# Second experts of a two-layer block on 8 cores: router weight and b2 applied once per expert behind the down products, weight rows spread over the partitions by DMA

## The chip, the cores and the metric

The kernel runs on 8 cores of one Trainium2 chip, each with 16 of the 128 sequences (1,024 tokens of 128 channels). The cores run the same program and exchange nothing. The metric is the device time of the slowest core in microseconds (us). TensorE multiplies matrices and transposes, VectorE (DVE) and ScalarE (ACT) work elementwise, GpSimd (POOL) too, SyncE (SP) issues DMAs.

## The reference, cut to what matters

The block adds four branches to x one after another: attention, experts, attention, experts. The change concerns the last, `_L1_ffn_ref`, called on the layer norm of x, and multiplied by tanh(g_ffn[1]):

```python
router_logits = jnp.einsum('bth,eh->bte', x, router_w)
topk_values, topk_indices = jax.lax.top_k(router_logits, 2)
topk_weights = jax.nn.softmax(topk_values, axis=-1)
h1 = jnp.einsum('bth,efh->btef', x, w1) + b1
h1 = jax.nn.gelu(h1, approximate=False)
expert_outputs = jnp.einsum('btef,ehf->bteh', h1, w2) + b2
topk_expert_outputs = jnp.take_along_axis(expert_outputs, topk_indices[..., None], axis=2)
mixed_output = jnp.sum(topk_expert_outputs * topk_weights[..., None], axis=2)
```

There are 8 experts with 512 hidden channels each, and every token has a weight for two of them. The kernel computes all 8 for every token, with a weight of 0 for six.

## The kernel before

`build` runs four blocks in turn: `attention_0`, `experts_0`, `attention_1`, `experts_1`. A block begins when every engine has ended the one before. Within a block the order on each engine is that in which the code is written, and semaphores tie the engines together.

**The layout.** In `experts_1` channels lie on the 128 partitions and tokens along the row. The core's 1,024 tokens are two groups, n = 0 and 1, of 512. The hidden channels of the 8 experts are 32 chunks of 128, four per expert: chunk q belongs to expert q // 4 and has r = q % 4. A step is g = 32 n + q, so there are 64. An f32 product is made of three fp32r products: high part by high part, high by low, low by high. A high part is a rounded copy, a low part is what is left: the value minus its high part.

**One step before.** TensorE makes the three up products of step g into one of four PSUM banks (lines 1566 to 1568), and the three down products of step g - 6 (`LAG`), all into one bank, `out_sum` (1539 to 1541). ScalarE writes `active`, the gelu of the up product (1611). VectorE multiplies it by the expert's router weight of each token (1644), which TensorE has spread over all partitions into the bank `spread`, once an expert, by a product with a column of ones and zeros (1548). The product of both is `hidden`. For r < 3 ScalarE makes its high part two steps later (1600), and POOL its low part (1515). For r = 3 VectorE makes both itself (1647, 1649). Both parts lie in a ring of 8 (`RING`). TensorE's down products of a step wait for its low part. The bias b2, times the weights, is two products more at the start of a group (1533, 1534). At the end of a group ScalarE copies `out_sum` into `yT` (1593), TensorE transposes it (1523), VectorE adds it to x with the gate as a factor (1631), and SyncE stores it (1505).

**Who waits.** TensorE's up product waits for the gelu of four steps before, since it takes over its bank; the gelu waits for `hidden` of four steps before. VectorE's product of a step with r < 3 waits for POOL's low part of an earlier step, since it takes over the row of `hidden`.

**The router.** The weights of group 0 are computed in the last part of `attention_1` and laid out at the start of `experts_1`. Those of group 1 are computed in between the steps of group 0, on VectorE: normalisation after steps 2 to 6, the low part of zT after step 13, comparison and ranking after steps 16 to 18, the weights after step 23, their two parts (`split_weights`) after step 24. TensorE transposes z after step 12, makes the logits after step 16, and transposes the weights' parts after step 27 (`turn_weights`). ScalarE keeps them in `weightsT` (`keep_weights`).

## Time and profile before

| | us |
|---|---|
| median of 3 plain runs | 435.34 |
| lowest and highest of them | 432.2, 436.65 |
| profiled run | 433.07 |
| its span on core 2, the slowest | 431.2 |
| spans of the other cores | 417.7 to 424.0 |
| busy on core 2: TensorE, VectorE, ScalarE, POOL | 373.9, 314.9, 231.2, 191.7 |

The span runs from the first to the last instruction of a core. Times in a row of the trace are counted from the span's start. TensorE's matmuls overlap, so the duration of one is longer than the time between two. "PEclk" is TensorE's granted clock as a share of 2.4 GHz; it has two levels, 1.00 and 0.50, and a value between them is a mean over the stretch. PE is TensorE, PEld its weight loading, DVE VectorE, ACT ScalarE, POOL GpSimd.

### The profile page before, as it was taken

To read this page: it belongs to the slowest core of one execution; us is meant where nothing else is said; L and a number is where in the kernel's file an instruction comes from. 1 tells how busy PE (TensorE), PEld (TensorE's weight loads), DVE (VectorE), ACT (ScalarE), POOL (GpSimd) and SP (SyncE) were. 2 spreads that over 40 slices of the span, in tenths; PEclk is the share of its full clock that TensorE was granted. 3 is DMA by queue.
4 is the path that set the end of the run, shared out by engine and by line. 5 is a ranking of instruction groups with operands and counts; after the bars stand their busy time and mean duration, and the time that the engine had idled before them with its cause. 6 is when DMAs were issued, how large, how long until landed. Compare 5 with 4: busy or idle time off the path is not lost. (4 is left out here: it accounts for less than half of the span.)

```text
span 431.2 us, 6166 instructions; the slowest of 8 cores (417.7 to 431.2 us)
## 1 busy us (share of the span) xinstructions
PE 373.9 (87%) x2142; PEld 306.1 (71%) x2142; DVE 314.9 (73%) x591; ACT 231.2 (54%) x398; POOL 191.7 (44%) x151
## 2 busy tenths in 40 slices
PE   2567889659999998999899999899898897999995
PEld 1455667447776786869699899699675675878873
DVE  4529478886778578347768767736968989999994
ACT  3463875724564644652744827411565665777662
POOL 4026164532445554330645508213415564676563
PEclk9978898787999999999999999757999999999998
DMA  4950111000000000003030201100000000000000
GB/s 151 202 173 21 43 62 62 0 2 0 2 0 1 2 0 0 2 3 96 0 99 2 65 36 41 57 0 2 0 2 0 0 2 1 0 2 24 1 2 24
DMA packets 5007, 12.76 MB, mean 30 GB/s; under 512 B 1632, under 2 KB 2288, under 8 KB 4720
## 3 DMA queue, kind: packets, MB, share of 16 engines
q1 hardware_dynamic: 3392, 8.10, 6.7%
q0 software_dynamic: 1152, 4.19, 3.2%
q8 instruction: 17, 0.28, 0.3%
q10 hardware_dynamic: 432, 0.07, 0.1%
q14 instruction: 14, 0.11, 0.1%
HBM read 11.84 MB, written 0.52 MB: 29 GB/s over the span
## 5 line engine op out<-in xcount | busy, mean ns | idle before, releaser
L1515 POOL TENSOR_TENSOR e_hidden_lo<-e_hidden,e_hidden_hi 128x512 fp32r<-128x512 f32 x48 | 63.6, 1350 | 53.9 <-ACT e_hidden_hi L1600 53.8
L947 POOL TENSOR_TENSOR e_hidden_lo<-e_hidden,e_hidden_hi 128x512 fp32r<-128x512 f32 x32 | 41.6, 1301 | 56.5 <-ACT e_hidden_hi L960 56.3
L1611 ACT ACTIVATE e_active<-e_up,b_sb 128x512 f32<-128x512 f32 x64 | 43.1, 682 | 6.2 <-PE e_up L1568 5.8
L1600 ACT ACTIVATE e_hidden_hi<-e_hidden 128x512 fp32r<-128x512 f32 x48 | 30.0, 627 | 28.8 <-DVE e_hidden L1644 28.8
L1644 DVE TENSOR_TENSOR e_hidden<-e_spread,e_active 128x512 f32<-128x512 f32 x64 | 41.6, 685 | 4.6 <-issue 2.9
L1027 DVE TENSOR_TENSOR e_raised<-e_up,e_gated 128x512 f32<-128x512 f32 (+1 forms) x34 | 23.4, 688 | 25.7 <-PE e_up L873 19.4
L1164 POOL TENSOR_TENSOR a_probs<-a_probs,a_rden 128x512 f32<-128x512 f32 x16 | 17.2, 1097 | 54.5 <-DVE a_rden L1221 54.5
L1375 PEld LDWEIGHTS a_scores<-ctxT_sb,fa_g 128*128 128x128 f32 x256 | 37.9, 227 | 0.9
L1375 PE MATMUL a_scores<-ctxT_sb,fa_g 128*128 128x64 f32 x256 | 36.7, 307 | 0.0
L970 ACT ACTIVATE e_gated<-e_gate 128x512 f32<-128x512 f32 (+1 forms) x34 | 20.2, 594 | 25.4 <-PE e_gate L873 25.4
L960 ACT ACTIVATE e_hidden_hi<-e_hidden 128x512 fp32r<-128x512 f32 x34 | 21.3, 628 | 19.8 <-DVE e_hidden L1009 19.5
L449 POOL TENSOR_TENSOR a_probs<-a_probs,a_rden 128x1024 f32<-128x1024 f32 x8 | 15.2, 1902 | 33.0 <-DVE a_rden L509 33.0
L1325 ACT ACTIVATE a_probs<-a_probs 128x1024 f32<-128x1024 f32 x8 | 8.5, 1058 | 34.1 <-DVE a_probs L1214 34.1
L1566 PE MATMUL e_up<-zT_hi,w_hi 128*128 128x512 f32 x64 | 25.7, 402 | 0.9 <-PEq L1104 0.9
L1568 PE MATMUL e_up<-zT_hi,w_lo 128*128 128x512 f32 x64 | 25.2, 393 | 0.0
L1567 PE MATMUL e_up<-zT_lo,w_hi 128*128 128x512 f32 x64 | 25.1, 392 | 0.0
L1649 DVE TENSOR_TENSOR e_hidden_lo<-e_hidden,e_hidden_hi 128x512 fp32r<-128x512 f32 x16 | 23.2, 1448 | 1.2
L723 PE MATMUL a_scores<-a_kz,a_qm 128*128 128x256 f32 x64 | 20.5, 478 | 3.2 <-ACT a_qm L601 3.2
L1009 DVE TENSOR_TENSOR e_hidden<-e_spread,e_raised 128x512 f32<-128x512 f32 x32 | 21.7, 679 | 0.0
L1647 DVE CAST e_hidden_hi<-e_hidden 128x512 fp32r<-128x512 f32 x16 | 20.3, 1270 | 1.5
L1212 DVE TENSOR_REDUCE a_top<-a_scores 128x16 f32<-128x1024 f32 x8 | 9.7, 1216 | 15.3 <-PE a_scores L1375 15.2
L723 PEld LDWEIGHTS a_scores<-a_kz,a_qm 128*128 128x128 f32 x64 | 14.9, 244 | 6.5 <-ACT a_qm L601 3.9
(297 smaller groups left out, 1122.4 us busy)
## 6 DMA issues: line engine op xcount, KB each, us to landing
a_staging<-in_w_moe POOLq DMA_DIRECT2D x8, 512.0 KB, 4.0
a_staging<-in_w_moe SPq DMA_DIRECT2D x5, 640.0 KB, 3.8
fa_g<-in_wq SPq DMA_DIRECT2D x1, 512.0 KB, 9.8
fa_g<-in_wk SPq DMA_DIRECT2D x1, 512.0 KB, 11.6
fa_g<-in_wv SPq DMA_DIRECT2D x1, 512.0 KB, 13.3
fa_g<-in_wo SPq DMA_DIRECT2D x1, 512.0 KB, 14.7
ctx_sb<-in_ctx SPq DMA_DIRECT2D x1, 512.0 KB, 12.5
out<-x_sb SPq DMA_DIRECT2D x2, 256.0 KB, 2.0
```

The lines of the kernel that those rows point to most:

```text
L723: last = pe.matmul(scores[:, t, half, :, b, :], q, kz[:, 2 * t + b, :, :], start=True, stop=True)
L947: pool.tensor_tensor(hidden_lo[:, g % RING, :], hidden[:, g % RING, :], hidden_hi[:, g % RING, :].bitcast(F32), ALU.subtract).then_inc(hid ...
L1027: dve.tensor_tensor(raised[0:m, g % 2, :], up[0:m, g % 2, :], gated[0:m, g % 2, :], ALU.mult).then_inc(raised_ready, 1)
L1375: last = pe.matmul(scores[:, t, r, b, :], fa.g[:, r, 2 * t + b, :, :].rearrange("p h i -> p (h i)"), s.ctxT[:, at:at + S], start=False, st ...
L1515: pool.tensor_tensor(hidden_lo[:, q % RING, :], hidden[:, r, :], hidden_hi[:, q % RING, :].bitcast(F32), ALU.subtract).then_inc(lo_by_pool, 1)
L1566: pe.matmul(up[:, q % 4, :], w_hi, z_hi, start=True, stop=False)
L1567: pe.matmul(up[:, q % 4, :], w_hi, z_lo, start=False, stop=False)
L1568: pe.matmul(up[:, q % 4, :], w_lo, z_hi, start=False, stop=True).then_inc(up_mm, 1)
L1600: act.activation(hidden_hi[:, q % RING, :], hidden[:, q % 4, :], ACT.Copy, bias=0.0).then_inc(hi_ready, 1)
L1611: act.activation(active[:, q % 4, :], up[:, q % 4, :], ACT.Gelu, bias=s.b1[:, q:q + 1]).then_inc(active_ready, 1)
L1644: dve.tensor_tensor(hidden[:, r, :], spread[:, e % 2, :], active[:, r, :], ALU.mult).then_inc(hidden_ready, 1)
L1649: dve.tensor_tensor(hidden_lo[:, q % RING, :], hidden[:, r, :], hidden_hi[:, q % RING, :].bitcast(F32), ALU.subtract).then_inc(lo_by_vecto ...
```

## The change

The router weight and b2 are applied behind the down products, once an expert, and no longer to the hidden values.

- TensorE: the down products of one expert go into a bank of their own, `out_e`, of which there are two. The 16 products that spread weights and the 4 with b2 are left out. The first down product of an expert waits until the combine of the expert two before has read its bank.
- ScalarE: the high part is made from `active`, one step behind the gelu instead of two. The copy into `yT` is left out.
- VectorE: for each step it subtracts the high part from `active` (`low`), for r = 3 behind its own cast. Twice an expert's product is left: behind step 4 k + 9 it combines expert k: (out_e + b2) times the spread weights (`combine`), and adds it to `total`.
- POOL has no part in this block.
- SyncE: the weights, transposed to 8 rows of 512, are stored in HBM, and each row is read back into all 128 partitions, 8 DMAs of 256 KB a group, into the tile `fa.g` of the attention, which is free by then.
- The weights are no longer split into parts; b2 is loaded as 128 x 8 and no longer split by POOL; four POOL instructions of the start fall away.

The diff, cut to its core:

```diff
+        self.weights = ctx.enter_context(nc.sbuf_tensor("f1_weights", [P, 4, E1], F32))
+        self.weights_rows = ctx.enter_context(nc.sbuf_tensor("f1_weights_rows", [E1, 512], F32))
+        self.rows = nc.dram_tensor("f1_rows", (GROUPS, E1, 512), F32, kind="Internal").ap()
+        self.weights_stored = ctx.enter_context(nc.semaphore("f1_weights_stored"))
...
 
     def weigh_two(self, dve, n):
         dve.wait_ge(self.tanh_out, n + 1)
-        dve.scalar_tensor_tensor(out=self.shifted[:, :, :], in0=self.shifted[:, :, :], scalar=1.0, in1=self.s.rank.sel[:, :, :],
-                                 op0=ALU.add, op1=ALU.mult)
-        dve.drain()
+        if n > 0:
+            dve.wait_ge(self.weights_mm, n)
+        dve.scalar_tensor_tensor(out=self.weights[:, :, :], in0=self.shifted[:, :, :], scalar=1.0, in1=self.s.rank.sel[:, :, :],
+                                 op0=ALU.add, op1=ALU.mult).then_inc(self.parts_ready, 1)
+
+    def turn_weights(self, pe, n, bank):
+        pe.wait_ge(self.parts_ready, n + 1)
+        for t in range(4):
+            last = pe.transpose(bank[0:E1, t * P:(t + 1) * P], self.weights[:, t, :], self.s.ident[:, :])
+        last.then_inc(self.weights_mm, 1)
+
+    def keep_weights(self, act, n, bank):
+        act.wait_ge(self.weights_mm, n + 1)
+        if n > 0:
+            act.wait_ge(self.weights_stored, 16 * n)
+        act.activation(self.weights_rows[:, :], bank[0:E1, :], ACT.Copy, bias=0.0).then_inc(self.weights_ready, 1)
+
+    def store_weights(self, sp, n):
+        sp.wait_ge(self.weights_ready, n + 1)
+        sp.dma_start(self.rows[n], self.weights_rows[:, :]).then_inc(self.weights_stored, 16)
+        sp.wait_ge(self.weights_stored, 16 * (n + 1))
...
-                rows = slice(0, 2 * E1)
-                pool.tensor_copy(s.b2_hi[rows, :], s.b2[:, :])
-                pool.drain()
-                pool.tensor_tensor(s.b2_lo[rows, :], s.b2[:, :], s.b2_hi[rows, :].bitcast(F32), ALU.subtract)
...
+        active = sb("active", [P, 4, 512])
+        part, total = sb("part", [P, 2, 512]), sb("total", [P, N, 512])
         hidden_hi, hidden_lo = sb("hidden_hi", [P, RING, 512], F32R), sb("hidden_lo", [P, RING, 512], F32R)
-        yT = sb("yT", [P, 512])
-
-        up, spread = ps("up", [P, 4, 512]), ps("spread", [P, 2, 512])
-        out_sum, turned = ps("out_sum", [P, 512]), s.late
-
-        up_mm, active_ready, spread_mm, hidden_ready = sem("up_mm"), sem("active_ready"), sem("spread_mm"), sem("hidden_ready")
-        hi_ready, lo_by_pool, lo_by_vector, down_mm = sem("hi_ready"), sem("lo_by_pool"), sem("lo_by_vector"), sem("down_mm")
-        yT_ready, y_mm, x_new, stored = sem("yT_ready"), sem("y_mm"), sem("x_new"), sem("stored")
+        attended_T = sb("attended_T", [P, 2 * P])
+
+        up, out_e = ps("up", [P, 4, 512]), ps("out_e", [P, 2, 512])
+        turned = s.late
+        spread = s.fa.g[:, :, :, :, :].rearrange("p c b h i -> p c (b h i)")
...
+            for n in range(N):
+                f1.store_weights(sp, n)
+                for e in range(E1):
+                    if n > 0:
+                        sp.wait_ge(combined, e + 1)
+                    sp.dma_start(spread[:, e, :], f1.rows[n, e].partition_broadcast(P)).then_inc(landed[e], 16)
...
-            def down_product(n, q):
-                e, r = q // 4, q % 4
+            def down_product(g):
+                q, k, r = g % C, g // 4, g % 4
                 w_hi, w_lo = s.w2_of(q)
-                hi, lo = hidden_hi[:, q % RING, :], hidden_lo[:, q % RING, :]
-                if q == 0:
-                    if n > 0:
-                        pe.wait_ge(yT_ready, n)
-                    pe.matmul(out_sum[:, :], s.b2_hi[:, :], s.weightsT[:, n, :], start=True, stop=False)
-                    pe.matmul(out_sum[:, :], s.b2_lo[:, :], s.weightsT[:, n, :], start=False, stop=False)
-                if r < 3:
-                    pe.wait_ge(lo_by_pool, 24 * n + 3 * e + r + 1)
-                else:
-                    pe.wait_ge(lo_by_vector, 8 * n + e + 1)
-                pe.matmul(out_sum[:, :], w_hi, hi, start=False, stop=False)
-                pe.matmul(out_sum[:, :], w_hi, lo, start=False, stop=False)
-                pe.matmul(out_sum[:, :], w_lo, hi, start=False, stop=(q == C - 1)).then_inc(down_mm, 1)
-
-            def spread_weights(n, q):
-                if q == 0:
-                    pe.wait_ge(f1.weights_ready, n + 1)
-                if C * n + q > 4:
-                    pe.wait_ge(hidden_ready, C * n + q - 4)
-                pe.matmul(spread[:, q // 4 % 2, :], s.pick1[:, q // 4:q // 4 + 1].broadcast_to([P, P]),
-                          s.weightsT[:, n, :], start=True, stop=True).then_inc(spread_mm, 1)
+                hi, lo = hidden_hi[:, g % RING, :], hidden_lo[:, g % RING, :]
+                if r == 0 and k > 1:
+                    pe.wait_ge(combined, k - 1)
+                pe.wait_ge(lo_ready, g + 1)
+                pe.matmul(out_e[:, k % 2, :], w_hi, hi, start=(r == 0), stop=False)
+                pe.matmul(out_e[:, k % 2, :], w_hi, lo, start=False, stop=False)
+                pe.matmul(out_e[:, k % 2, :], w_lo, hi, start=False, stop=(r == 3)).then_inc(down_mm, 1)
...
-            def keep_y(n):
-                act.wait_ge(down_mm, C * (n + 1))
-                act.activation(yT[:, :], out_sum[:, :], ACT.Copy, bias=0.0).then_inc(yT_ready, 1)
-
-            def hidden_high(n, q):
-                if q % 4 < 3:
-                    act.wait_ge(hidden_ready, C * n + q + 1)
-                    if C * n + q - 7 > 0:
-                        act.wait_ge(down_mm, C * n + q - 7)
-                    act.activation(hidden_hi[:, q % RING, :], hidden[:, q % 4, :], ACT.Copy, bias=0.0).then_inc(hi_ready, 1)
-
-            act.activation(yT[:, 0:2 * P], attended, ACT.Identity, bias=s.b_out[:, 0:1]).then_inc(attended_T_ready, 1)
+            def high(g):
+                if g % 4 < 3:
+                    act.wait_ge(active_ready, g + 1)
+                    if g >= RING:
+                        act.wait_ge(down_mm, g - RING + 1)
+                    act.activation(hidden_hi[:, g % RING, :], active[:, g % 4, :], ACT.Copy, bias=0.0).then_inc(hi_ready, 1)
...
-            def finish_hidden(n, q):
-                e, r = q // 4, q % 4
-                dve.wait_ge(active_ready, C * n + q + 1)
-                dve.wait_ge(spread_mm, 8 * n + e + 1)
-                if r < 3:
-                    if 24 * n + 3 * e + r - 2 > 0:
-                        dve.wait_ge(lo_by_pool, 24 * n + 3 * e + r - 2)
+            def low(g):
+                hi, lo = hidden_hi[:, g % RING, :], hidden_lo[:, g % RING, :]
+                if g % 4 < 3:
+                    dve.wait_ge(hi_ready, 3 * (g // 4) + g % 4 + 1)
                 else:
-                    if C * n + q - 7 > 0:
-                        dve.wait_ge(down_mm, C * n + q - 7)
-                dve.tensor_tensor(hidden[:, r, :], spread[:, e % 2, :], active[:, r, :], ALU.mult).then_inc(hidden_ready, 1)
-                if r == 3:
+                    dve.wait_ge(active_ready, g + 1)
+                    if g >= RING:
+                        dve.wait_ge(down_mm, g - RING + 1)
+                    dve.tensor_copy(hi, active[:, g % 4, :])
                     dve.drain()
-                    dve.tensor_copy(hidden_hi[:, q % RING, :], hidden[:, r, :])
+                dve.tensor_tensor(lo, active[:, g % 4, :], hi.bitcast(F32), ALU.subtract).then_inc(lo_ready, 1)
+
+            def combine(k):
+                n, e = k // E1, k % E1
+                dve.wait_ge(landed[e], 16 * (n + 1))
+                dve.wait_ge(down_mm, 4 * k + 4)
+                dve.scalar_tensor_tensor(out=part[:, k % 2, :] if e else total[:, n, :], in0=out_e[:, k % 2, :], scalar=s.b2[:, e:e + 1],
+                                         in1=spread[:, e, :], op0=ALU.add, op1=ALU.mult).then_inc(combined, 1)
+                if e:
                     dve.drain()
-                    dve.tensor_tensor(hidden_lo[:, q % RING, :], hidden[:, r, :], hidden_hi[:, q % RING, :].bitcast(F32),
-                                      ALU.subtract).then_inc(lo_by_vector, 1)
-                    dve.drain()
+                    add = dve.tensor_tensor(total[:, n, :], total[:, n, :], part[:, k % 2, :], ALU.add)
+                    if e == E1 - 1:
+                        add.then_inc(total_ready, 1)
...
             for n in range(N):
                 for q in range(C):
-                    finish_hidden(n, q)
+                    g = C * n + q
+                    low(g)
+                    if g % 4 == 1 and g > 8:
+                        combine(g // 4 - 2)
```

What stands now on the engines. VectorE, before, from the middle of group 0 in `experts_1` (e_hidden is the product, e_hidden_hi and e_hidden_lo its parts, f_shifted the router's):

```order
L282 TENSOR_TENSOR f_shifted<-f_logit,f_middle 128x32
L1644 TENSOR_TENSOR e_hidden<-e_spread,e_active 128x512
L1647 CAST e_hidden_hi<-e_hidden 128x512
L1649 TENSOR_TENSOR e_hidden_lo<-e_hidden,e_hidden_hi 128x512
L1644 TENSOR_TENSOR e_hidden<-e_spread,e_active 128x512 x4
L1647 CAST e_hidden_hi<-e_hidden 128x512
L1649 TENSOR_TENSOR e_hidden_lo<-e_hidden,e_hidden_hi 128x512
L291 SCALAR_TENSOR_TENSOR f_shifted<-f_shifted,rank_sel 128x32
L1644 TENSOR_TENSOR e_hidden<-e_spread,e_active 128x512
```

The same place now (e_part is one expert's weighted output, e_total the sum, fa_g the tile with the spread weights):

```order
L286 TENSOR_TENSOR f_shifted<-f_logit,f_middle 128x32
L1630 CAST e_hidden_hi<-e_active 128x512
L1632 TENSOR_TENSOR e_hidden_lo<-e_active,e_hidden_hi 128x512 x3
L1638 SCALAR_TENSOR_TENSOR e_part<-e_out_e,b_sb,fa_g 128x512
L1642 TENSOR_TENSOR e_total<-e_total,e_part 128x512
L1632 TENSOR_TENSOR e_hidden_lo<-e_active,e_hidden_hi 128x512
L1630 CAST e_hidden_hi<-e_active 128x512
L1632 TENSOR_TENSOR e_hidden_lo<-e_active,e_hidden_hi 128x512
L297 SCALAR_TENSOR_TENSOR f_weights<-f_shifted,rank_sel 128x32
L1632 TENSOR_TENSOR e_hidden_lo<-e_active,e_hidden_hi 128x512 x2
```

The four products of an expert are gone, each step has a subtraction, and one combine with its sum stands in each expert's four steps.

TensorE, before, at step 38 and behind it, where group 1's down products begin (b_hi and b_lo are the parts of b2, pick the column of ones and zeros):

```order
L1533 MATMUL e_out_sum<-weightsT,b_hi 128x512
L1534 MATMUL e_out_sum<-weightsT,b_lo 128x512
L1539 MATMUL e_out_sum<-e_hidden_hi,w_hi 128x512
L1540 MATMUL e_out_sum<-e_hidden_lo,w_hi 128x512
L1541 MATMUL e_out_sum<-e_hidden_hi,w_lo 128x512
L1566 MATMUL e_up<-zT_hi,w_hi 128x512
L1567 MATMUL e_up<-zT_lo,w_hi 128x512
L1568 MATMUL e_up<-zT_hi,w_lo 128x512
L1539 MATMUL e_out_sum<-e_hidden_hi,w_hi 128x512
L1540 MATMUL e_out_sum<-e_hidden_lo,w_hi 128x512
L1541 MATMUL e_out_sum<-e_hidden_hi,w_lo 128x512
L1548 MATMUL e_spread<-weightsT,pick 128x512
```

The same place now:

```order
L1564 MATMUL e_up<-zT_hi,w_hi 128x512
L1565 MATMUL e_up<-zT_lo,w_hi 128x512
L1566 MATMUL e_up<-zT_hi,w_lo 128x512
L1547 MATMUL e_out_e<-e_hidden_hi,w_hi 128x512
L1548 MATMUL e_out_e<-e_hidden_lo,w_hi 128x512
L1549 MATMUL e_out_e<-e_hidden_hi,w_lo 128x512
L1564 MATMUL e_up<-zT_hi,w_hi 128x512
L1565 MATMUL e_up<-zT_lo,w_hi 128x512
L1566 MATMUL e_up<-zT_hi,w_lo 128x512
```

The two bias products and the product into e_spread are gone, and nothing else stands in their place.

SyncE, before, in `experts_1`:

```order
L1505 DMA out<-x_sb 128x512 x2
```

And now (f_weights_rows is the tile of 8 rows, f_rows its copy in HBM):

```order
L314 DMA f_rows<-f_weights_rows 8x512
L1526 DMA fa_g<-f_rows 128x512 x8
L314 DMA f_rows<-f_weights_rows 8x512
L1526 DMA fa_g<-f_rows 128x512 x8
L1529 DMA out<-x_sb 128x512 x2
```

Two stores and sixteen broadcasts have come in front of the stores of x.

## Rows read from the trace of the kernel before

**Rows 1.** Cores: span, mean granted TensorE clock.

```profile
core 2: 431.2 us, clock 0.937
...
core 7: 424.0 us, clock 0.958
```

**Rows 2.** Windows, core 2: length, busy PE PEld DVE ACT POOL, PEclk, DMA.

```profile
275.00:295.00 20.00, 19.58 (x88) 19.00 (x88) 10.45 (x20) 3.69 (x7) 2.04 (x2) 0.51 0.07 24
317.00:370.00 53.00, 46.12 (x202) 34.96 (x203) 46.23 (x82) 33.54 (x58) 27.83 (x21) 1.00 0.00 1
370.00:417.00 47.00, 47.00 (x206) 37.81 (x205) 43.85 (x48) 32.79 (x56) 30.45 (x24) 1.00 0.02 7
```

**Rows 3.** Timeline: start, duration, engine, line, tiles, [idle before].

```profile
316.99 0.47 PE L1566 MATMUL e_up<-zT_hi,w_hi 128*128 128x512 f32 x1 [0.92 <-PEq L1104]
...
365.52 0.39 PE L1566 MATMUL e_up<-zT_hi,w_hi 128*128 128x512 f32 x1
...
417.19 0.40 PE L1566 MATMUL e_up<-zT_hi,w_hi 128*128 128x512 f32 x1
...
427.38 0.65 PE L1523 MATMUL late<-ident_sb,e_yT 128*128 128x128 f32 x4 [0.69 <-ACT e_yT L1593]
428.07 0.75 DVE L1631 SCALAR_TENSOR_TENSOR x_sb<-late,gates_sb,x_sb 128x512 f32<-128x512 f32 x1 [3.00 <-PE late L1523]
```

**Rows 4.** Timeline, one expert: the spread products, the products on VectorE.

```profile
400.70 2.66 DVE L1644 TENSOR_TENSOR e_hidden<-e_spread,e_active 128x512 f32<-128x512 f32 x4 [0.19 <-issue]
...
401.20 0.39 PE L1548 MATMUL e_spread<-weightsT,pick 128*128 128x512 f32 x1
...
406.86 2.66 DVE L1644 TENSOR_TENSOR e_hidden<-e_spread,e_active 128x512 f32<-128x512 f32 x4 [0.19 <-issue]
406.99 0.39 PE L1548 MATMUL e_spread<-weightsT,pick 128*128 128x512 f32 x1
```

**Rows 5.** Groups by line, 330 to 431.2: busy, mean, idle before.

```profile
L1515 POOL TENSOR_TENSOR e_hidden_lo<-e_hidden,e_hidden_hi 128x512 fp32r<-128x512 f32 x45 | 59.8, 1354 | 38.6 <-ACT e_hidden_hi L1600 38.5
L1644 DVE TENSOR_TENSOR e_hidden<-e_spread,e_active 128x512 f32<-128x512 f32 x59 | 38.3, 685 | 4.1 <-issue 2.6 <-ACT e_active L1611 0.6 <-POOL e_hidden_lo L1515 0.2
L1611 ACT ACTIVATE e_active<-e_up,b_sb 128x512 f32<-128x512 f32 x56 | 37.8, 682 | 5.0 <-PE e_up L1568 4.7
L1600 ACT ACTIVATE e_hidden_hi<-e_hidden 128x512 fp32r<-128x512 f32 x44 | 27.5, 627 | 25.1 <-DVE e_hidden L1644 25.1
L1649 DVE TENSOR_TENSOR e_hidden_lo<-e_hidden,e_hidden_hi 128x512 fp32r<-128x512 f32 x15 | 22.5, 1499 | 1.1
```

**Rows 6.** Timeline: cast and subtraction in and outside a pause of POOL.

```profile
355.94 0.43 DVE L1647 CAST e_hidden_hi<-e_hidden 128x512 fp32r<-128x512 f32 x1
...
356.44 0.69 DVE L1649 TENSOR_TENSOR e_hidden_lo<-e_hidden,e_hidden_hi 128x512 fp32r<-128x512 f32 x1
...
402.13 3.98 POOL L1515 TENSOR_TENSOR e_hidden_lo<-e_hidden,e_hidden_hi 128x512 fp32r<-128x512 f32 x3 [2.17 <-ACT e_hidden_hi L1600]
...
403.45 1.52 DVE L1647 CAST e_hidden_hi<-e_hidden 128x512 fp32r<-128x512 f32 x1
...
405.04 1.62 DVE L1649 TENSOR_TENSOR e_hidden_lo<-e_hidden,e_hidden_hi 128x512 fp32r<-128x512 f32 x1
```

**Rows 7.** Waits, 330 to 431.2: total, times, longest.

```profile
PEld e_out_sum L1539 <- POOL e_hidden_lo L1515: 6.3, 8, 2.2
```

**Rows 8.** Windows of lines 1644, 1647 and 1649 alone: busy on VectorE.

```profile
317.00:370.00 53.00, 18.47 (x29) 1.00 0.00 1
...
317.00:370.00 53.00, 7.17 (x7) 1.00 0.00 1
...
317.00:370.00 53.00, 8.56 (x7) 1.00 0.00 1
```

**Rows 9.** DMA issues: queue, size, us to landing.

```profile
a_staging<-in_w_moe POOLq DMA_DIRECT2D x8, 512.0 KB, 4.0
...
out<-x_sb SPq DMA_DIRECT2D x2, 256.0 KB, 2.0
```

More of the change, by code:

```diff
@@ L1678, in _ @@
                             f1.weigh_two(dve, 1)
-                        if q == 24:
-                            f1.split_weights(dve, 1, f1.shifted[:, :, :])
                     elif q == 12:
                         update(0)
+            for k in range(2 * E1 - 2, 2 * E1):
+                combine(k)
             update(N - 1)
```

50 lines of the change are left out of this document (17 added, 33 removed).

## Prediction

> **What bounds the kernel now.** I read the cores first. Core 2 ends last, at 431.2 us; core 7 is next at 424.0 [rows 1]. Between 275 and 295 us core 2 ran at a granted clock of 0.51, so at the lower level (1.2 GHz) nearly throughout [rows 2]. That is in the second attention, which the change does not touch, so I carry those microseconds along. The profiled run took 433.07 us, 1.9 more than the span; the median of the three plain runs is 435.34, another 2.3 more.
>
> The second experts' stage runs from the first up product to the last update of x. Its first up product starts at 316.99, the up product of step 28 at 365.52, the 64th and last at 417.19, the last update at 428.07 [rows 3]. So there are 48.5 us for steps 0 to 27, 51.7 for steps 28 to 63, and 10.9 of tail: 111.1 in all.
>
> In the second half TensorE is busy for all of 47.00 us, at clock 1.00; in the first 53 us it is busy for 46.1 only [rows 2]. Two e_spread products, which come once in 25 products, start at 401.20 and 406.99: 5.79 us, or 0.232 us a product [rows 4]. (A matmul's mean of 0.4 us is no price, since matmuls overlap.) VectorE takes 6.16 us for the same expert, 400.70 to 406.86 [rows 4]. It is therefore no faster than TensorE, with nothing left for the routing work of token group 1, which the first half adds.
>
> What makes VectorE slow is in the groups by line: the subtraction on it costs 1499 ns in the mean, where the product of the same shape costs 685 ns; POOL's subtractions take 1354 ns each [rows 5]. Two places tell why. POOL runs from 402.13 for 3.98 us, and the cast and the subtraction beside and behind it take 1.52 and 1.62. At 355.94, in a pause of POOL, the same two take 0.43 and 0.69 [rows 6]. The longest waits of TensorE in the stage end on POOL's e_hidden_lo, 6.3 us in eight of them [rows 7].
>
> **TensorE.** Removed are 16 e_spread and 4 bias products, and nothing is added: 6 products a step are left, 64 x 6 = 384. Where TensorE is full, its time is the count times 0.232. Steps 28 to 63: 35 steps x 6 x 0.232 = 48.7, and 0.6 for the four transposes of group 0's sum, together 49.3 against 51.7: **2.4 us less**.
>
> Steps 0 to 27: 28 up and 22 down groups are 150 products, 34.8 us. To them come transposes and logits: about 2.7 us, an estimate from 0.65 for the four transposes in the tail [rows 3] and the number of the small products. That is 37.5, if nothing waits. Whether VectorE lets it run so must be worked out.
>
> **VectorE, per expert.** The new order is four subtractions, one cast, one combine and, from expert 1 on, one sum. Subtraction 0.69 and cast 0.43 from the place where POOL pauses; the combine reads PSUM, one value per partition and a row tile, as the update of x does, 0.75 [rows 3]; the sum has the form of the subtraction, 0.69. 4 x 0.69 + 0.43 + 0.75 + 0.69 = 4.63, with drains about 4.9, under TensorE's 24 x 0.232 = 5.57. ScalarE has 4 x 0.682 + 3 x 0.627 = 4.6 [rows 5], less than 5.57 too.
>
> In the first 53 us VectorE is busy 46.2 [rows 2], of which products, casts and subtractions take 18.5 + 7.2 + 8.6 [rows 8]; the other 12 us are routing and normalisation, some of it stretched by POOL: I take 8. About 2.5 of this lies before the first subtraction, which can start at 3.9 us as the first product does now. Until the weights of group 1 are ready (behind the subtraction of step 23) there come 24 subtractions (16.6), 6 casts (2.6), four combines and three sums (5.1), 5.5 of routing and 2 of drains: 3.9 + 31.8 = 35.7. TensorE asks for them in step 27, at about 36.9. So cover is thin: 1.2 us. I add 0.7 for one short wait at the logits, which want ScalarE's copies of zT and VectorE's part of it. So steps 0 to 27 take 38.2 instead of 48.5: **10.3 less**.
>
> **The tail.** After the last up product starts come its 3 products and 6 down groups, 21 x 0.232 = 4.9; with the down group of step 57, 24 x 0.232 = 5.6 and 0.15 for the last to end. Then combine 0.75, drain and sum 0.75, transposes 0.7, and the update can start: 8.0 against 10.9, **2.9 less**. VectorE's sum is new on this path, ScalarE's copy is gone from it. What TensorE loses now in the tail, waiting on POOL's subtractions, is gone since POOL has no part any more.
>
> **Waits that are added.** SyncE stores the 8 rows (16 KB), waits, and sends eight broadcasts of 256 KB, then the same for group 1; each of these also waits for the combine that read the row tile before. Queued behind them on SyncE are only the stores of x. No row shows such a broadcast. The nearest is the store of x, 256 KB, 2.0 us to landing; 512 KB loads of the weights land in 4.0 [rows 9]. So between 0.7 us (four such loads share out their time in flight) and 4 us each; I take 2.0. Store from about 319.2, landed 321.3, first broadcast landed by 324, the eighth by 338. The first combine stands behind step 9's subtraction, at about 331, and one comes each 5.6 us after. For group 1 the rows are ready at about 358, the first is landed near 363, and the combine that wants it comes near 374. Nothing. TensorE's wait for the combine of two experts before comes 5 steps (7 us) behind the place where that combine becomes possible; VectorE needs some 4 of these. Nothing either. The weights' parts (one cast, one subtraction of 32 elements) and POOL's four bias instructions at the start fall away; the latter lie inside POOL's own waits, the loading of b2 in 128 short pieces too: nothing.
>
> **Sum.** 10.3 + 2.4 + 2.9 = 15.6. 433.07 - 15.6 = 417.5 for a run like the profiled one; at the median, 435.34 - 15.6 = **419.7 us**.
>
> **The rule weighed.** The Trainium skill, page "SBUF — State Buffer", section on the two sides of SBUF, says that VectorE and GpSimd share a port pair by an exclusive lock, held for a whole instruction, and that a VectorE instruction with two SBUF inputs, or one in a two-port mode, takes part in it. By that rule all of the new subtractions and sums would be open to blocking, and are not blocked once POOL is idle. By the lock the sum is the one above. With the mean of 1.50 us instead it is that of the first rival. The trace agrees with the lock: 1.62 beside POOL, 0.69 in its pause.
>
> **Rivals.**
> - *Two SBUF inputs are slow by themselves.* The means speak for it (1499 ns); the 0.69 in POOL's pause speaks against it. Then an expert costs 5 x 1.50 + 1.52 + 0.75 = 9.8 us on VectorE, 16 of them 156, plus 8 of routing and 3 of tail: 167 instead of 111, a time of about 491 us. It turns slower than before where a subtraction costs over about 0.9 us. Chance 0.03.
> - *The broadcasts are slow* (128 reads of one row, on eight cores at once). 16 of them and two stores must fit into the stage: slower than before from (111 - 10) / 16 = 6.3 us each, against 2.0 to 4 in the rows; at 8 us the time would be 462 us. Chance 0.04.
> - *VectorE is late in the first half.* If drains and routing cost 3 to 6 us more than I allow, the margin of 1.2 is gone and TensorE waits at the logits and at the weights: 422 to 426 us. Chance 0.13.
> - *The clock elsewhere changes.* The 20 us at the lower level on core 2 came behind a stretch no different in kind on the other cores. If in the new program no core has it, the slowest is one like core 7, 7.2 us earlier: 409 to 414. If one core has it in the new stage too, half a dozen us more: 425 to 430. Chances 0.12 and 0.06.
> - *The forecast itself*, 416 to 423: 0.62.
>
> The range reaches to the rivals on both sides: 410 to 427. A measurement of this kernel can tell about 1% from no change. Faster by over 1% (under 431.0) is the forecast, the late VectorE and the clock: 0.92. Within 1%: 0.03, the mildest of the first two rivals. Slower: 0.05, the rest of them.
>
> **What would show it.** In the new profile: subtractions at about 0.69 and the cast at 0.43 us on VectorE, POOL idle from the start of the stage; up product 28 at 38 us into the stage and the last at 87 to 88; last update at about 95.5. TensorE's steps at 1.39 us throughout. No wait of VectorE on a DMA. If the subtraction is near 1.5, the first rival holds; a combine that waits for fa_g shows the second; waits of TensorE at the logits and weight transposes over 2 us the third. Wrong would be the whole sum if TensorE did not fill the time that VectorE leaves it, for instance if steps came at over 1.5 us though all inputs were there.

## The result, and the profile after

The changed kernel takes 415.67 us in the median of four runs (411.49 to 420.51), the kernel before, on the same chip, 434.29 (432.2 to 436.65); the ratio of the medians is 0.957. Comparing fast runs alone, of the changed kernel those of 413.38 and 411.49, the ratio is 0.950 with a 95% interval from 0.937 to 0.963, and in a repeat on another chip (below), with medians of 419.4 and 433.73, it is 0.966 with 0.954 to 0.977. The profiled run took 417.96 us. Cores, changed kernel (span, mean granted TensorE clock):

```profile
core 0: 406.4 us, clock 0.963
core 1: 416.2 us, clock 0.936
...
core 5: 416.2 us, clock 0.940
core 6: 410.6 us, clock 0.956
core 7: 405.4 us, clock 0.959
```

As in [rows 1], one or two cores stand 10 us behind the rest, at a lower mean clock. The windows of core 1 show where (columns as in [rows 2]):

```profile
275.00:295.00 20.00, 20.00 (x94) 19.71 (x94) 10.23 (x17) 3.26 (x5) 2.04 (x2) 0.51 0.01 3
315.50:355.00 39.50, 38.24 (x167) 30.84 (x168) 31.39 (x76) 29.63 (x53) 0.00 (x0) 0.96 0.17 55
355.00:405.00 50.00, 50.00 (x223) 40.58 (x222) 39.08 (x63) 38.53 (x64) 0.00 (x0) 1.00 0.15 49
```

From 275 to 295 us, in the second attention, TensorE was granted 0.51, as on core 2 of before [rows 2]. In the changed stage POOL does nothing, VectorE is busy for 39 of 50 us in the second half (43.85 of 47 before, [rows 2]), and TensorE is full there. The groups by line of core 1, from 315 to 416 us, answer to [rows 5]:

```profile
L1601 ACT ACTIVATE e_active<-e_up,b_sb 128x512 f32<-128x512 f32 x64 | 43.9, 690 | 20.8 <-PE e_up L1566 18.5 <-DVE e_hidden_lo L1632 2.2
L1632 DVE TENSOR_TENSOR e_hidden_lo<-e_active,e_hidden_hi 128x512 fp32r<-128x512 f32 x64 | 43.8, 690 | 15.5 <-ACT e_hidden_hi L1592 13.6
L1592 ACT ACTIVATE e_hidden_hi<-e_active 128x512 fp32r<-128x512 f32 x48 | 30.0, 626 | 0.0
L1638 DVE SCALAR_TENSOR_TENSOR e_part<-e_out_e,b_sb,fa_g 128x512 f32<-128x512 f32 x14 | 10.4, 746 | 0.0
L1642 DVE TENSOR_TENSOR e_total<-e_total,e_part 128x512 f32<-128x512 f32 x14 | 9.7, 692 | 1.3
L1630 DVE CAST e_hidden_hi<-e_active 128x512 fp32r<-128x512 f32 x16 | 6.8, 422 | 0.1
```

The subtraction on VectorE costs 690 ns where it cost 1499, the cast 422, and VectorE now waits for ScalarE's high parts, so it keeps up. The steps on TensorE, from the timeline of core 1 (it answers to [rows 3]; L1564 is the first up product of a step, here of steps 0, 28 and 63, L1619 the update):

```profile
315.50 0.47 PE L1564 MATMUL e_up<-zT_hi,w_hi 128*128 128x512 f32 x1 [1.02 <-PEq L1120]
...
355.68 0.48 PE L1564 MATMUL e_up<-zT_hi,w_hi 128*128 128x512 f32 x1
...
404.74 0.40 PE L1564 MATMUL e_up<-zT_hi,w_hi 128*128 128x512 f32 x1
...
410.70 0.74 DVE L1638 SCALAR_TENSOR_TENSOR e_part<-e_out_e,b_sb,fa_g 128x512 f32<-128x512 f32 x1
411.53 0.69 DVE L1642 TENSOR_TENSOR e_total<-e_total,e_part 128x512 f32<-128x512 f32 x1
412.28 0.42 PEld L1537 LDWEIGHTS late<-ident_sb,e_total 128*128 128x128 f32 x4 [2.21 <-DVE e_total L1642]
412.28 0.66 PE L1537 MATMUL late<-ident_sb,e_total 128*128 128x128 f32 x4 [1.77 <-DVE e_total L1642]
412.98 0.75 DVE L1619 SCALAR_TENSOR_TENSOR x_sb<-late,gates_sb,x_sb 128x512 f32<-128x512 f32 x1 [0.75 <-PE late L1537]
```

That is 40.2, 49.1 and 8.2 us, 97.5 in all. Core 1 has one short piece at the lower level in the first part (mean 0.96 above), and so have cores 2, 4, 6 and 7; they take 40.2 to 40.3 us for steps 0 to 27. Cores 0, 3 and 5 stay at 1.00 throughout the stage and take 38.6 to 38.8. Cores 0 and 5 give 38.7, 49.5 and 8.2: 96.5 us (added up before rounding), against 111.1 before. Over all cores the stage takes 95.9 to 98.0; before it took 110.7 to 113.1. From core 2 of before to core 1 of the changed kernel it is 13.6 us shorter.

The clock bears on two of these numbers. Cores 1 and 5 of before had a mean of 0.96 in steps 0 to 27 and took 48.5 us, no longer than core 2 at 1.00, whose TensorE waited within them for low parts, for VectorE's products and for the weights. The changed kernel, where one such wait is left, takes 1.5 us more at the same mean. And the tail of before differs by core. These are its windows on core 2 and on core 1 (columns as in [rows 2]):

```profile
417.19:428.07 10.88, 8.39 (x29) 5.27 (x27) 7.38 (x8) 3.38 (x6) 5.16 (x4) 0.84 0.00 0
404.00:414.46 10.46, 7.21 (x29) 4.42 (x27) 7.42 (x8) 3.42 (x6) 5.21 (x4) 1.00 0.00 0
```

Core 2 was granted 0.84 and took 10.9 us, core 1, and core 5 too, at 1.00 took 10.5. All gains below are counted from core 2, so 0.4 us of each gain in the tail goes with the lower clock of this one core.

Waits of core 1, from 302 to 416 us (total, times, longest), answer to [rows 7]:

```profile
ACT e_active L1601 <- PE e_up L1566: 18.5, 43, 3.1
DVE e_hidden_lo L1632 <- ACT e_hidden_hi L1592: 13.6, 21, 1.6
...
PEld late L161 <- DVE zT_lo L154: 1.7, 1, 1.7
PE late L161 <- DVE zT_lo L154: 1.3, 1, 1.3
```

TensorE no longer waits for low parts. One wait inside the stage is left, 1.3 us at the logits (L161). No engine waits for a broadcast. These are SyncE's first rows on core 1 (timeline) and the row of the page on DMA issues:

```profile
317.65 0.30 SPq L314 DMA_DIRECT2D f_rows<-f_weights_rows  x1
319.20 3.64 SPq L1526 DMA_DIRECT2D fa_g<-f_rows  x8
```

```profile
fa_g<-f_rows SPq DMA_DIRECT2D x16, 256.0 KB, 4.9
```

On core 1 a broadcast lands 4.9 us after its issue in the median (3.1 to 6.9), not 2.0; the medians of the other cores are 4.4 to 6.5. The first is used at about 331 us.

### The profile page after: what moved, and what is told of

It reads as the page before. It is cut to its first block and busy times, and to the rows that moved or that the text cites. A ratio compares the mean times of both kernels' runs of the same rounds, so it can differ in the third digit from the quotient of the medians.

```text
span 416.2 us, 6059 instructions; the slowest of 8 cores (405.4 to 416.2 us)
## 1 busy us (share of the span) xinstructions
PE 365.7 (88%) x2122; PEld 302.9 (73%) x2122; DVE 293.3 (70%) x601; ACT 231.0 (56%) x396; POOL 127.1 (31%) x99
## 5 line engine op out<-in xcount | busy, mean ns | idle before, releaser
L963 POOL TENSOR_TENSOR e_hidden_lo<-e_hidden,e_hidden_hi 128x512 fp32r<-128x512 f32 x32 | 41.6, 1301 | 56.8 <-ACT e_hidden_hi L976 56.5
L1632 DVE TENSOR_TENSOR e_hidden_lo<-e_active,e_hidden_hi 128x512 fp32r<-128x512 f32 x64 | 43.8, 690 | 15.5 <-ACT e_hidden_hi L1592 13.6
L976 ACT ACTIVATE e_hidden_hi<-e_hidden 128x512 fp32r<-128x512 f32 x34 | 21.3, 628 | 19.8 <-DVE e_hidden L1025 19.6
L1592 ACT ACTIVATE e_hidden_hi<-e_active 128x512 fp32r<-128x512 f32 x48 | 30.0, 626 | 0.0
L1564 PE MATMUL e_up<-zT_hi,w_hi 128*128 128x512 f32 x64 | 26.0, 406 | 1.0 <-PEq L1120 1.0
L1406 PE MATMUL late<-a_u_hi,mn_hi 128*128 128x256 f32 x64 | 19.2, 300 | 0.0
L1407 PE MATMUL late<-a_u_lo,mn_hi 128*128 128x256 f32 x64 | 18.8, 294 | 0.0
L887 PE MATMUL e_gate<-zT_hi,w_hi 128*128 128x512 f32 (+1 forms) x34 | 14.7, 431 | 4.7 <-PEq L376 4.7
```

The source lines that it names most:

```text
L963: pool.tensor_tensor(hidden_lo[:, g % RING, :], hidden[:, g % RING, :], hidden_hi[:, g % RING, :].bitcast(F32), ALU.subtract).then_inc(hid ...
L976: act.activation(hidden_hi[:, g % RING, :], hidden[:, g % RING, :], ACT.Copy, bias=0.0).then_inc(hidden_hi_ready, 1)
L1564: pe.matmul(up[:, q % 4, :], w_hi, z_hi, start=True, stop=False)
L1592: act.activation(hidden_hi[:, g % RING, :], active[:, g % 4, :], ACT.Copy, bias=0.0).then_inc(hi_ready, 1)
L1632: dve.tensor_tensor(lo, active[:, g % 4, :], hi.bitcast(F32), ALU.subtract).then_inc(lo_ready, 1)
```

## The experiments

In all tables the columns are steps 0 to 27, steps 28 to 63, tail, and their sum, measured in each profile between the rows shown above, on core 0 unless said otherwise. They tell parts apart by tenths of a microsecond, where whole runs scatter by 10 and more. Sums are of unrounded times. The core shown was at clock 1.00 throughout the stage, but for core 2 of before in its tail (above) and core 0 of e2 in steps 0 to 27, with a mean of 0.96, at which core 1 of before took its 48.5 us too.

| kernel | 0 to 27 | 28 to 63 | tail | sum |
|---|---|---|---|---|
| before (core 2) | 48.5 | 51.7 | 10.9 | 111.1 |
| only POOL out (`e2_low_on_vector`) | 48.7 | 51.7 | 8.2 | 108.6 |
| only weight and b2 behind (`e9_pool_and_products`) | 42.6 | 51.3 | 8.2 | 102.1 |
| behind, POOL out (`e4_more_products`) | 40.8 | 51.3 | 8.2 | 100.3 |
| behind, 20 products fewer (`e3_pool_kept`) | 41.8 | 49.5 | 8.2 | 99.5 |
| changed (all three) | 38.7 | 49.5 | 8.2 | 96.5 |

**Is it POOL that makes VectorE slow?** `e1_pool_beside` adds to the changed kernel 48 subtractions on POOL, on tiles that nobody else uses:

```diff
+        @block.gpsimd
+        def _(pool):
+            for g in range(N * C):
+                if g % 4 < 3:
+                    pool.wait_ge(hi_ready, 3 * (g // 4) + g % 4 + 1)
+                    pool.tensor_tensor(beside[:, :], ctx_a, ctx_b, ALU.subtract)
+                    pool.drain()
```

> The changed kernel, and POOL is given back 48 subtractions of 128x512, one behind each high part of ScalarE as before, but on tiles that nobody else uses: reading two f32 tiles of the context, writing a tile that nothing reads. No engine waits for POOL. Stage, first up product to last update: 96.5 to 97.5 us in the changed kernel, 111 to 113 before. Theory A (a VectorE instruction on SBUF alone cannot run beside a POOL instruction that reads SBUF, whatever the data): the four subtractions, the cast and the sum of an expert (3.9 us) and POOL's three (3.9 us) take turns, 7.8 to 8.5 us an expert instead of 5.57, the stage 132 to 144 us, single subtractions of VectorE at 1.3 to 1.7 us. Theory B (what cost time before was that TensorE had to wait for POOL's late results): nobody waits for POOL here, so the stage stays at 96 to 98 us and the subtraction at 0.69.

The time was 442.1 us, over the 435.9 that the kernel before takes beside it. The stage took 55.4, 58.5 and 12.7: 126.7 us. Groups and waits of core 0:

```profile
L1539 POOL TENSOR_TENSOR e_beside<-ctx_sb 128x512 f32<-128x512 f32 x48 | 70.5, 1468 | 56.3 <-ACT e_hidden_hi L1602 54.8
L1642 DVE TENSOR_TENSOR e_hidden_lo<-e_active,e_hidden_hi 128x512 fp32r<-128x512 f32 x64 | 67.3, 1086 | 4.7 <-ACT e_hidden_hi L1602 3.0
L1652 DVE TENSOR_TENSOR e_total<-e_total,e_part 128x512 f32<-128x512 f32 x14 | 12.7, 909 | 1.3
L1640 DVE CAST e_hidden_hi<-e_active 128x512 fp32r<-128x512 f32 x16 | 12.1, 754 | 0.1
L1648 DVE SCALAR_TENSOR_TENSOR e_part<-e_out_e,b_sb,fa_g 128x512 f32<-128x512 f32 x14 | 10.4, 740 | 0.0
```

```profile
PEld e_out_e L1557 <- DVE e_part L1648: 12.2, 9, 2.4
...
PEld e_out_e L1557 <- DVE e_hidden_lo L1642: 7.9, 12, 2.5
```

No tile is shared and no semaphore ties POOL's work to VectorE's, yet the subtraction goes from 690 to 1086 ns, the sum from 692 to 909, the cast from 422 to 754. The combine, with one input in PSUM and one in SBUF, keeps its 740. The single rows of core 0 show it more sharply: 41 of the 64 subtractions run beside one of POOL and take 1308 ns in the mean, up to 1797, while the other 23 take 678 to 694. So POOL makes them slow. That two SBUF inputs are not slow by themselves was shown by the 690 ns of the changed kernel, which ended the first rival. The size was below what I expected (132 to 144 us for the stage), since 23 subtractions met no instruction of POOL. In steps 0 to 27 TensorE, which now waits, was granted 0.88 only, so a part of the loss there may be the clock's; steps 28 to 63, at 1.00, take 9.0 us more.

**What must POOL do to disturb?** `e6_pool_memset` has memsets in place of POOL's subtractions; they write 128 x 1024 elements and read nothing.

```diff
-                    pool.tensor_tensor(beside[:, :], ctx_a, ctx_b, ALU.subtract)
+                    pool.memset(beside[:, :], 0.0)
```

> The changed kernel, and POOL writes zeros into an unused tile of 128x1024 behind each high part (0.96 us each in the profile of before), 48 times: POOL is busy, but reads nothing. Theory A1 (VectorE is stopped only by a POOL instruction that reads SBUF, as the Trainium skill, page 'SBUF — State Buffer', has it for VectorE instructions with two SBUF inputs): the subtraction stays at 0.69 us and the stage at 96 to 98 us; the cast, a two-port copy, may still wait. Theory A2 (any POOL instruction on SBUF stops it): subtractions of 1.0 us and more in the mean, the stage 105 to 120 us.

Two runs: 421.35 and 412.38. The stage took 98.5 us (40.7, 49.5, 8.2), 0.5 over the range of the first theory. The groups of core 0:

```profile
L1538 POOL MEMSET e_beside<- 128x1024 f32 x48 | 45.8, 955 | 54.0 <-ACT e_hidden_hi L1601 53.2
L1641 DVE TENSOR_TENSOR e_hidden_lo<-e_active,e_hidden_hi 128x512 fp32r<-128x512 f32 x64 | 43.6, 691 | 13.7 <-ACT e_hidden_hi L1601 12.0
...
L1651 DVE TENSOR_TENSOR e_total<-e_total,e_part 128x512 f32<-128x512 f32 x14 | 9.7, 693 | 1.3
L1639 DVE CAST e_hidden_hi<-e_active 128x512 fp32r<-128x512 f32 x16 | 8.4, 524 | 0.1
L113 DVE TENSOR_SCALAR z<-x_sb,ln_mean,ln_rstd 128x128 f32<-128x128 f32 x4 | 2.5, 885 | 0.0
```

Beside a memset the subtraction and the sum keep their 691 and 693 ns; 45 of the 64 subtractions do run beside one and take 684 to 694. The cast is stretched to 524 and the normalisation of z to 885, though: four of the 16 casts meet a memset and take 831 in the mean, the others 422, and three of the four normalisations take 969 to 1160 instead of 342. The first half takes 2.0 us more. TensorE's wait at the logits is 2.2 us, 1.0 longer than on core 0 of the changed kernel, and one of 0.4 at the weights is new:

```profile
PE late L161 <- DVE zT_lo L154: 2.2, 1, 2.2
PE late L303 <- DVE f_weights L297: 0.4, 1, 0.4
```

So POOL being busy is not enough: it depends on which instructions of the two engines meet.

**Is it enough to take POOL out of the old form?** `e2_low_on_vector` is the kernel before with POOL's subtractions made by VectorE.

```diff
-        @block.gpsimd
...
+                    low(C * n + q - 2)   # VectorE: hidden_lo = hidden - hidden_hi, for r < 3
```

> The kernel before, with one thing changed: the low parts that POOL made are made by VectorE, two steps behind the product; the weight is still applied to the hidden values, TensorE still spreads it, POOL idles in the stage. VectorE per expert: 4 products of 0.685, 4 subtractions of 0.69, a cast of 0.43, with gaps 6.2 to 6.3 us, against 6.16 before and 4.9 in the changed kernel. Theory A (VectorE's load per expert decides, and the weight behind the products is what lowers it): no gain or a loss, the stage 110 to 122 us, since the routing comes on top of 6.2 us. Theory B (POOL was the only harm): the stage falls to TensorE's bound, 100 to 102 us.

It took 430.5 us; the stage took 108.6, between the ranges of the two theories. Here are its groups, core 0:

```profile
L1634 DVE TENSOR_TENSOR e_hidden<-e_spread,e_active 128x512 f32<-128x512 f32 x64 | 42.6, 684 | 1.8 <-ACT e_active L1601 0.8 <-issue 0.7 <-PE e_spread L1538 0.2
L1646 DVE TENSOR_TENSOR e_hidden_lo<-e_hidden,e_hidden_hi 128x512 fp32r<-128x512 f32 x48 | 32.8, 685 | 1.5
...
L1637 DVE CAST e_hidden_hi<-e_hidden 128x512 fp32r<-128x512 f32 x16 | 6.8, 428 | 1.5
```

Each instruction is as short as in the changed kernel, but there are more of them: 4 x 0.684 + 4 x 0.69 + 0.43 = 5.9 us an expert, still more than the 25 x 0.232 = 5.8 of TensorE. Steps 0 to 27 gain nothing (48.7), and 2.7 us of the tail, 0.4 of them the clock's, are all that is won. VectorE is busy for 42.5 us of steps 0 to 27, and was for 42.1 before: what its instructions lost in length they gained in number. TensorE waits there for its low parts (core 0, 308 to 356 us):

```profile
PE e_out_sum L1529 <- DVE e_hidden_lo L1646: 4.9, 4, 2.0
```

Without POOL contention VectorE still does not keep up; it needs fewer instructions too.

**Is it enough to apply the weight behind?** `e3_pool_kept` is the changed kernel with POOL making the low parts of r < 3; `e4_more_products` is the changed kernel with 20 more products on TensorE, into a bank of their own at the places of the old ones; `e9_pool_and_products` has both.

```diff
+            for g in range(N * C):                      # e3, e9: POOL
+                if g % 4 < 3:
+                    pool.wait_ge(hi_ready, 3 * (g // 4) + g % 4 + 1)
+                    pool.tensor_tensor(hidden_lo[:, g % RING, :], active[:, g % 4, :], hidden_hi[:, g % RING, :].bitcast(F32),
+                                       ALU.subtract).then_inc(lo_by_pool, 1)
...
+                for _ in range(count):                  # e4, e9: TensorE, 20 in all
+                    pe.matmul(spare[:, :], s.w_hi[:, 0:P], s.zT_hi[:, n, :], start=True, stop=True)
```

> The changed kernel, but POOL makes the low parts of the first three chunks of an expert as it did before; the fourth, the cast, the combine and the sum stay with VectorE. Theory A (weight and b2 behind the products make the gain, and the work would also fit with POOL): VectorE has 0.69 + 0.43 + 0.75 + 0.69 = 2.6 us an expert, POOL 3.9, together 6.5 where they exclude each other, of which the combine (0.75) can run beside POOL: 5.8 against TensorE's 5.57. Stage 98 to 104 us, ratio to before 0.96 to 0.98, single subtractions and sums of VectorE at 1.3 to 1.7 us. Theory B (that POOL has no part is most of the gain): stage 108 us or more, ratio above 0.985.

> The changed kernel, with 20 products of 128x512 more on TensorE, at the places where the 16 spreading and the 4 bias products stood, into a spare bank that nobody reads. Theory A (TensorE is the bound of the stage now, through both halves): 20 x 0.232 = 4.6 us longer, stage 101 to 102 us, ratio to before about 0.96. Theory B (VectorE or ScalarE still set part of it): the products fall in part into TensorE's waits, and the stage grows by under 3 us.

> The changed kernel with both of the two things put back at once: GpSimd makes the low parts of r < 3 (as in e3_pool_kept) and TensorE has the 20 products more (as in e4_more_products). What is left of the change is that weight and b2 are applied behind the output products. Theory A, that the two parts hardly overlap in their effect: 20 products added 3.9 us to the stage and GpSimd's part 3.1, of which the products' share in the first half only counts where VectorE lets TensorE run full. Steps 0 to 27 near 42.5 to 43.9 us, steps 28 to 63 at 51.3, tail 8.2, in all 102 to 103.5, against 111.1 before; so the weight behind the products alone is worth 7.5 to 9 us, nearly all of it in steps 0 to 27. Theory B, that with both back VectorE and TensorE are as tight as before (which would make the gain a matter of either one): steps 0 to 27 near 48, second half near 52, in all 108 or more.

Times: e3 421.44 us in the median of four runs (414.62 to 424.56), e4 425.6 of four (414.81 to 426.33), e9 426.33 of one. The stages are in the table; e3 and e9 hold theirs on every core (99.3 to 100.9 and 102.0 to 102.1). e9's groups show VectorE disturbed again:

```profile
L1655 DVE TENSOR_TENSOR e_hidden_lo<-e_active,e_hidden_hi 128x512 fp32r<-128x512 f32 x16 | 21.4, 1339 | 1.2
L1665 DVE TENSOR_TENSOR e_total<-e_total,e_part 128x512 f32<-128x512 f32 x14 | 17.9, 1278 | 1.3
L1653 DVE CAST e_hidden_hi<-e_active 128x512 fp32r<-128x512 f32 x16 | 13.2, 824 | 6.7 <-ACT e_active L1625 6.7
```

Even with a subtraction of 1339, a sum of 1278 and a cast of 824 ns, an expert costs VectorE 1.34 + 1.28 + 0.82 + 0.75 = 4.2 us, since three of four subtractions are POOL's and the four products are gone. Hence 9.0 of the 14.6 us come with the weight behind the products: 5.9 in steps 0 to 27, 2.7 in the tail. e9 has the rest of the change too (the broadcasts, the high parts one step earlier, no parts of the weights), and no run takes these apart from the products. POOL's share, with the weight behind, is 3.0 us (e3 against changed), or 1.7 beside the extra products (e9 against e4), all in steps 0 to 27. There TensorE waits in e3 at the weights, as the third rival named it, and at the transposes of z, a little ahead of the logits:

```profile
PEld late L144 <- DVE z L113: 2.5, 1, 2.5
PEld late L303 <- DVE f_weights L297: 2.4, 1, 2.4
```

The 20 products are worth 2.5 us beside a disturbed VectorE (e9 against e3) and 3.8 with POOL out (e4 against changed), where 20 x 0.232 = 4.6 was expected. By e4's rows ten of them stand in steps 0 to 27 and ten in steps 28 to 63, 2.3 us each; measured are 2.1 and 1.8. In the first half 0.2 of it is the wait at the logits, 1.0 us in e4 and 1.2 on core 0 of the changed kernel. In the second, between up products without extras, the timeline has 1.38 to 1.39 us in e4, but 1.40 on core 0 of the changed kernel (1.39 on its cores 1 and 3, whose second half is 49.1; against that e4 takes 2.2 more). That spread of 1% in the spacing makes 0.5 of the missing 0.8, and its cause stays open. So the parts don't simply add up: in the first half each of them is worth more once the other is in, and in the tail either POOL out or the weight behind takes the time from 10.9 to 8.2, and the second one to come finds nothing left.

**Do the broadcasts matter?** `e5_more_broadcasts` sends twelve more, six a group, into tiles that nobody reads.

```diff
                     sp.dma_start(spread[:, e, :], f1.rows[n, e].partition_broadcast(P)).then_inc(landed[e], 16)
+                    if e < 6:
+                        if n > 0:
+                            sp.wait_ge(extra[e], 16)
+                        sp.dma_start(elsewhere[e], f1.rows[n, e].partition_broadcast(P)).then_inc(extra[e], 16)
```

> The changed kernel, and SyncE sends six of the eight broadcasts of each group a second time, into tiles that nobody uses any more: 28 broadcasts of 256 KB instead of 16. In the changed kernel one took 3.1 to 6.9 us to land (median 4.9) and no engine waited for one. Theory A (the transfers lie under the products with much room): no wait of VectorE on a DMA, the stage 96 to 98 us, landing times up to 9 us. Theory B (the traffic into SBUF slows the engines, or the broadcasts are near their limit): the stage over 99 us.

The one run took 411.08 us, and the stage 95.9 to 97.5 on the eight cores, as in the changed kernel. The landing goes to 6.0 us in the median on core 0 and to 8.3 on core 3, and still nothing waits for a DMA. Transfers of this size are covered, and the second rival is out.

**How large is the difference, and can the rest be had?** `e7_after_again` repeats the changed kernel with more runs. `e8_polished` moves the logits of group 1 to one step later, and makes the last combine, sum, transposes, update and store in two halves.

```diff
-                        if q == 16:
+                        if q == 17:
                             f1.logits(pe, 1, turned)
...
+                pieces = [slice(0, 256), slice(256, 512)] if e == E1 - 1 else [slice(0, 512)]
+                for c in pieces:
+                    last = dve.scalar_tensor_tensor(out=part[:, k % 2, c] ...
```

> The changed kernel as it is, timed in five rounds against the kernel before. The stage is shorter by 14 to 15 us in every core; if nothing else moved, the times differ by 14 to 16 us, a ratio of 0.963 to 0.968. If the ratio is near 0.950, as the first measurement had it, about 6 us came from outside of this stage.

> The changed kernel with two small edits: the router's logits of group 1 one step later (step 17, with the comparison and the ranking behind it), and the last expert's combine and sum, the last transposes, update and store in two halves of 256 tokens. If the wait of 1.0 to 1.3 us at the logits goes away: steps 0 to 27 take 37.6 to 38.0 us instead of 38.7. Tail: the halves overlap, 7.6 us instead of 8.3 to the start of the last update, which is itself half as long. Together 1.5 to 2 us, ratio to the changed kernel 0.995 to 0.996, which the times alone will hardly show. The rival: the weights' margin behind step 23 is gone, TensorE waits at step 27 instead, and steps 0 to 27 stay at 38.7 us or more.

e7: 419.4 us in the median of seven (409.54 to 424.51) against 433.73 of twelve (424.14 to 453.28), 14.3 us less. e8: the stage is 95.2 to 95.7 us (core 0: 38.3, 49.1, 7.9), where the cores of the changed kernel that stay at 1.00 take 95.9 to 96.5. That is 0.8 us less, and not the 1.5 to 2 expected: 0.4 in steps 0 to 27, where the wait at the logits is gone but short ones at the weights and at a combine come instead, and 0.4 in the tail. In whole runs (420.7 in the median of seven, 410.22 to 440.57) this cannot be seen.

More is gained on the other cores. In the profiles of the changed kernel (the result's and e7's) five of eight cores have a mean clock of 0.96 in steps 0 to 27, lower behind the wait at the logits, and take 40.2 to 40.3 us. In e8's profile all eight are at 1.00 and take 38.3. That the wait brings the lower clock is not shown by this: in e3 TensorE waits 2.1 and 2.0 us at other places of these steps, and all eight cores stay at 1.00 there.

Why they scatter is seen when the executions are sorted by whether some core has a mean clock under 0.945, as core 2 of before has, with its 20 us at the lower level. (That such a core has these 20 us is seen only where there is a profile.) These are all executions of the two kernels for which the cores' spans and clocks are on record, but for two of before in which the four cores of a die ran at a mean clock of 0.80 to 0.85:

| | with such a core | without |
|---|---|---|
| before | 14 runs, median 434.6 | 5 runs, 424.7 |
| changed | 7 runs, median 420.2 | 4 runs, 411.8 |

Like against like, the change gives 14.5 us with such a core and 12.9 without (ratios of 0.967 and 0.970). The stage alone gives 14.6 between cores that keep their clock in steps 0 to 63, 14.2 if the tail of before is taken at clock 1.00 too, and 13.6 between the slowest cores. The 18.6 us of the first measurement came from four runs of before that all lie at 432 or above, beside four of the changed kernel of which two have such a core and two do not; the ratio of 0.950 compares just these two with before, and so says too much.

## Why the prediction was right, and where it was not

**The sum.** Predicted for the three parts were 10.3, 2.4 and 2.9 us less, 15.6 together, with a stage of 95.5. Measured on cores 0 and 5, which keep their clock: 9.8, 2.2 and 2.6 less, 14.6 together, a stage of 96.5. Each term was too hopeful by a few tenths, and 0.4 of the 2.6 is the clock in the tail of before, which the prediction's 10.9 held unseen.

**Steps 0 to 27** (38.2, measured 38.7). The wait at the logits was put at 0.7 and is 1.2 on core 0, which is the difference. Not foreseen is that the slower clock now costs something here: five of eight cores take 1.5 us more. The 1.2 us of cover ahead of the weights held: no wait there. In e3, with VectorE busy for 36.1 us of these steps instead of 31.7, it was gone, and TensorE waited 2.0 us at the weights and 2.1 at the transposes of z.

**Steps 28 to 63** (49.3, measured 49.1 to 49.5). TensorE is full, and the count times 0.232 holds.

**The tail** (8.0, measured 8.2). From the last up product to the combine it took 5.96 us instead of 5.75; combine, sum, transposes and update were as priced. What the prediction did not see is that this gain comes twice over: e2 and e9 each have all of it.

**VectorE.** Priced at 0.69, 0.43, 0.75 and 0.69, measured 0.690, 0.422, 0.746 and 0.692. Reading the price from the single place where POOL paused [rows 6], and not from the mean of 1499 [rows 5], was what decided the forecast, and e1 shows that it was POOL. The account of what was slow was incomplete, however: what it says of what makes VectorE slow names only the stretched subtraction and cast. By e2 and e9 the number of VectorE's instructions carries more of the gain than their stretching (2.5 us with the stretching gone alone, 9.0 with fewer instructions and the stretching kept).

**The rule weighed.** The Trainium skill, page "SBUF — State Buffer", section "SBUF: two separate sides", has the exclusive lock taking in two-port instructions of VectorE, and those with two SBUF inputs only against an instruction of GpSimd that reads SBUF. e1 agrees with it (690 to 1086 ns for two SBUF inputs, the combine from PSUM unmoved at 740 to 746). So does e6: beside a memset, which reads nothing, only the cast and z are stretched, the two-input subtraction is not. The prediction left that condition out; it made no difference here, as POOL's instructions of before were subtractions.

**The broadcasts.** This step was mis-sized: 2.0 us each were taken from the store of x, 4.9 in the median were measured on core 1, above the upper bound of 4. The first still lands before 324 there and is used at 331, so the answer (nothing) stood on the cover and not on the price.

**The clock elsewhere.** This step failed as put: "so I carry those microseconds along" took the 20 us at the lower level for a property of the program, and "if in the new program no core has it" for one rival of 0.12. It differs from execution to execution of the same kernel: 14 of the 19 of before in the table have such a core, 7 of the 11 of the changed one. The four runs of the result straddle the two groups, and so their median lies at 415.67, 4.0 under the forecast, while each step of the sum promised slightly too much. That the forecast and the median lie this close is in part luck. The repeat's median, 419.4, is next to 419.7, but it too is a mix, five with such a core and two without.

## What to carry to other kernels

Where VectorE and GpSimd run side by side, read a price from a place where the other one pauses, not from the mean; and before moving work, count the instructions that each engine issues per unit of the loop beside what TensorE takes for it, since shorter instructions help little (2.5 us in e2) as long as there are too many. Factors that are the same for a whole sum belong behind it: 64 products became 16 combines and 14 sums here, and with that came 9.0 of 14.6 us (e9). Gains of separate edits overlap where they cut the same tail and help each other where they relieve two engines that are both full, so run each alone before adding them up, and sort runs by the clock of their cores before reading a difference of 1%.

## What the runs showed of the hardware that was not expected

- A memset on POOL leaves VectorE's two-input subtraction alone (691 ns), but stretches its cast (422 to 524 ns) and its normalisation of 128 x 128 (342 to 885 ns); the size of the last, and that it costs TensorE 1.0 us at the logits, was not expected. A subtraction on POOL stretches the two-input forms as well.
- Small instructions lose most. In e1 an operation of VectorE on 128 x 4 elements with two SBUF inputs (L101) took 1208 ns beside POOL, and 164 without.
- A row of 2 KB read from HBM into all 128 partitions, eight queued at a time on each of eight cores, lands in 4.4 to 6.5 us in the median of a core; with six more between them, in 6.0 to 8.3.
- The same mean clock of 0.96 in steps 0 to 27 costs nothing before, where TensorE also waits for VectorE and POOL, and 1.5 us in the changed kernel, where it is nearly full (busy for 37.5 of 38.7 us).
- The spacing of 128x512 fp32r products at clock 1.00, with TensorE full, is not one number: 49.52 us for steps 28 to 63 on cores 0 and 5 of the changed kernel and 49.06 on cores 1 and 3, with the same instructions. Why is open.
- Whether a core gets 20 us at the lower clock level in the second attention changes from execution to execution, with the same program. Nothing tried here explains it.
